# Every other weight tile of the encoders fetched through GpSimd's queue instead of SyncE's

## The edit

Of the tiles 9 to 53, the odd ones (23 tiles) are issued by GpSimd, each behind the same wait for its buffer; the even ones and all others stay on SyncE. A buffer that receives tiles from both queues has a semaphore for each, and ScalarE waits on that of the queue that brings the tile. In GpSimd's program the loads stand behind the reload of the bias rows and ahead of the gathers of the embedding rows.

```diff
+TWO_QUEUES = range(9, 3 * KT + 6)
...
+        pool_in = [sem(f"pool_in{i}") for i in range(RING)]
...
         def landed(s):
-            i, earlier = place(s)
-            return raw_in[i], 16 * (earlier + 1)
+            i, by_pool = place(s)[0], s in TWO_QUEUES[::2]
+            same = sum(place(x)[0] == i and (x in TWO_QUEUES[::2]) == by_pool for x in range(s + 1))
+            return (pool_in if by_pool else raw_in)[i], 16 * same
...
                 for s in range(RING, SPLIT):
-                    load(s)
+                    if s not in TWO_QUEUES[::2]:
+                        load(s)
...
                 pool.dma_start(rows[0:2 * ROWS, :].bitcast(F32),
                                b_split.rearrange("t m p f -> (t m) (p f)")).then_inc(rows_in, 16)
+
+                for s in TWO_QUEUES[::2]:
+                    pool.wait_ge(*used(before(s)))
+                    pool.dma_start(raw_tile(s), io["w_stream"][s]).then_inc(landed(s)[0], 16)
 
                 pool.wait_ge(ids_in, 16)
                 for i in range(NT):
```

## The computation

```python
def enc(W1, b1, g, be, W2, b2):                      # W1, W2: 2048 x 2048, float32
    h = jax.nn.gelu(_ln(x @ W1.T + b1, g, be), approximate=False)
    return (h @ W2.T + b2).reshape(Bsz, N, D)
sr = enc(er_W1, er_b1, er_g1, er_be1, er_W2, er_b2)
si = enc(ei_W1, ei_b1, ei_g1, ei_be1, ei_W2, ei_b2)
...                                                  # attention of the 4 states, rotation by int_W
f = jnp.cos(phase) * strength[..., None]
...                                                  # support, measurement, post layer
h = jnp.concatenate([z, r_x], axis=1)
h = jnp.maximum(h @ W_top1 + b_top1, 0.0)
h = jnp.maximum(h @ W_top2 + b_top2, 0.0)
y = h @ W_top3
```

## The kernel as it stood

| what | value |
|---|---|
| median of 3 runs | 406.56 us (406.24 to 438.91) |
| the profiled execution | 407.16 us, its span on the slowest core 405.1 us |
| TensorE (PE) busy | 383.4 us, 95% of the span |
| VectorE (DVE) busy | 298.5 us, 74% |
| ScalarE (ACT) busy | 270.9 us, 67% |
| GpSimd (POOL) busy | 16.8 us, 4% |
| SyncE's queue (hardware) | 14354 packets, 94.90 MB, 68.8% of 16 engines' span |
| GpSimd's queue (software) | 288 packets, 0.27 MB, 0.3% |
| splits of a tile on ScalarE (L396) | 78, 1929 ns each; 55.8 us of idle time before them, 55.6 us of it ended by a landing tile |

### One profiled run, no edit

One profiled execution on the slowest core, in us unless ns is written; L12 is line 12 of the kernel. 1 busy time (PEld: TensorE's weight loads), 2 busy tenths in 40 slices (PEclk: granted clock), 3 DMA queues, 4 the chain that ended last, 5 costly groups with the idle time before them and its releaser, 6 DMA issues. The chain is left out here.

```text
span 405.1 us, 5188 instructions; the slowest of 8 cores (399.8 to 405.1 us)
## 1 busy us (share of the span) xinstructions
PE 383.4 (95%) x2163; PEld 313.7 (77%) x2163; DVE 298.5 (74%) x285; ACT 270.9 (67%) x291; POOL 16.8 (4%) x21
## 2 busy tenths in 40 slices
PE   1889899799999999999999999999999999999997
PEld 0657577586787767877888888878888899999987
DVE  1577677867988679879657689646989668899650
ACT  3565466799858997787945797666597685343333
POOL 3001510000000000000000000003000000000000
PEclk9999999999999999999999999999999999999999
DMA  7999999999999999999399941052204249790000
GB/s 196 336 345 332 316 337 345 341 325 325 345 338 345 331 335 328 341 345 333 135 335 311 353 152 77 2 210 105 104 19 190 105 143 356 254 336 2 2 2 0
DMA packets 14665, 95.50 MB, mean 236 GB/s; under 512 B 1767, under 2 KB 1800, under 8 KB 3496
## 3 DMA queue, kind: packets, MB, share of 16 engines
q1 hardware_dynamic: 14354, 94.90, 68.8%
q0 software_dynamic: 288, 0.27, 0.3%
HBM read 95.09 MB, written 0.08 MB: 235 GB/s over the span
## 5 line engine op out<-in xcount | busy, mean ns | idle before, releaser
L674 DVE TENSOR_TENSOR w_lo<-raw,w_hi 128x2048 fp32r<-128x2048 f32 x78 | 177.8, 2290 | 51.6 <-ACT w_hi L396 51.3
L396 ACT ACTIVATE w_hi<-raw 128x2048 fp32r<-128x2048 f32 x78 | 149.9, 1929 | 55.8 <-DMA raw<-w_stream 55.6
L1085 PE MATMUL ps<-w_lo,x_hi 128*128 128x512 f32 x124 | 35.6, 408 | 4.8 <-DVE w_lo L674 4.5
L1080 PE MATMUL ps<-w_hi,x_hi 128*128 128x512 f32 x124 | 35.2, 406 | 4.0 <-ACT w_hi L396 3.9
L1085 PE MATMUL ps<-w_lo,h_hi 128*128 128x512 f32 x128 | 35.3, 398 | 1.7 <-DVE w_lo L674 1.4
L1080 PE MATMUL ps<-w_hi,h_hi 128*128 128x512 f32 x128 | 34.7, 392 | 0.0
L1085 PEld LDWEIGHTS ps<-w_lo,x_hi 128*128 128x128 f32 x124 | 22.1, 190 | 15.8 <-DVE w_lo L674 12.0
L1082 PE MATMUL ps<-w_hi,h_lo 128*128 128x512 f32 x128 | 34.3, 390 | 0.0
L1082 PE MATMUL ps<-w_hi,x_lo 128*128 128x512 f32 x124 | 34.1, 398 | 0.0
L1080 PEld LDWEIGHTS ps<-w_hi,x_hi 128*128 128x128 f32 x124 | 23.0, 192 | 12.0 <-ACT w_hi L396 5.2
L1085 PEld LDWEIGHTS ps<-w_lo,h_hi 128*128 128x128 f32 x128 | 23.2, 188 | 9.5 <-DVE w_lo L674 5.2
(11 more groups left out here) (198 smaller groups left out, 615.7 us busy)
## 6 DMA issues: line engine op xcount, KB each, us to landing
raw<-w_stream SPq DMA_DIRECT2D x78, 1024.0 KB, 10.5
head_top_x<-w_stream SPq DMA_DIRECT2D x4, 1024.0 KB, 9.4
head_meas<-w_stream SPq DMA_DIRECT2D x2, 1024.0 KB, 9.8
x_raw<-xT SPq DMA_DIRECT2D x4, 256.0 KB, 11.6
raw<-w_stream SPq DMA_DIRECT2D x4, 256.0 KB, 7.6
extra_raw<-w_stream SPq DMA_DIRECT2D x1, 1024.0 KB, 4.7
head_x<-xT SPq DMA_DIRECT2D x1, 1024.0 KB, 7.0
head_post<-w_stream SPq DMA_DIRECT2D x1, 1024.0 KB, 7.5
```

The source lines that it names most:

```text
L396: act.activation(w_tile(s)[0], raw_tile(s), ACT.Identity).then_inc(hi_done, 1)
L674: dve.tensor_tensor(lo, raw_tile(s), hi.bitcast(F32), ALU.subtract).then_inc(lo_done, 1)
L1080: pe.matmul(ps[:, base + j, :], hi[:, k, :], wh[:, j * BANK:(j + 1) * BANK], start=k == 0, stop=False)
L1085: last = pe.matmul(ps[:, base + j, :], hi[:, k, :], wl[:, j * BANK:(j + 1) * BANK], start=False, stop=False)
```

## Timing with the edit

The kernel now needs 1.2% more time.

The changed kernel took 417.41 us in the median of 4 runs (410.75 to 423.17), the kernel before 406.4 us (median of 4). In two of the four runs some cores had a lower granted clock of TensorE, and the comparison leaves such runs out: the other two, 410.75 and 411.7 us, stand to the kernel before as 1.0118 (95% interval 1.0097 to 1.014), a loss of about 4.8 us. The profiled execution took 410.75 us; its slowest core has a span of 408.6 us.

The account below looks back on a forecast made before the run. The prediction took the full DMA engines to bound the encoder stage, with TensorE nearly as tight. The kernel before, 406.6 us, plus 2 us left from late tile 9 gave about 408.5 us, between 402 and 417 us.

Parts of the forecast that it names:

- the range: Whole kernel: predicted time between 402 and 417 us.
- A second queue gives no more GB/s: Encoder stage, 60 to 185 us: engines already full at 334 to 340 GB/s, so no more rate from a second queue.
- The same bytes on the same engines, so no price for the queue itself: Encoder stage: a second queue shares the same 16 engines and moves the same bytes; no loss was counted for it.
- GpSimd's loads stand behind the bias reload and tile 9 comes late: Near 40 us: tile 9 issued at 40.2, landing near 46.5 us; TensorE waits 4 to 5 us, some 3 us new.
- The DMA engines stay busy meanwhile, and a part is won back: After tile 9: SyncE runs ahead with tiles 10, 12 and 14, leaving 2 us of loss at the stage's end.
- The feared rival, a software queue that moves large tiles worse: Following 140 us: 317 against 337 GB/s adds 9 us, about 417 us; slower by over 2% had chance 0.22.
- The gathers behind the loads cost nothing: Four table-row gathers move from 40 to near 165 us, GpSimd being free until 272.77 us: no cost.

Follow-up runs that it names:

- two other kernels with the gap: Changed kernel with only tiles 9, 11 and 13 on GpSimd's queue, 424.44 us; changed kernel with the bias reload issued behind those tiles, 424.07 us.

## Looking back

### Why the prediction was wrong

The forecast was a loss of 2 us, 408.5 us in all; the loss was 4.8 us (1.0118, 1.0097 to 1.014), and the median of all four runs, 417.41 us, lay just above the range. That a loss was forecast at all was in the main luck: it was to come from tile 9 alone, and came mostly from tiles behind it.

The main cause of the loss is the second queue on the tiles behind the first three. With all 23 tiles on GpSimd's queue, and with 32 extra matmuls that keep TensorE busy while it waits for tile 9, the kernel stood at 1.0067 (1.0042 to 1.0093) and on a second occasion at 1.0096 (1.0078 to 1.0114). With only tiles 9, 11 and 13 there, just as late, and the same matmuls, it stood at 1.0008 (0.9987 to 1.003), on another chip; each stands against the kernel before on its own chip. The difference, 0.6 to 0.9% or 2.4 to 3.6 us, is the price of the other 20 tiles on a second queue.

How they cost it is shown in part. The order changed: ScalarE's waits for tiles 15 to 53 grew from 143.1 to 162.4 us over eight cores, 2.4 us a core, with 30 us more before GpSimd's tiles and 11 us less before SyncE's. The price is not even: with those matmuls, tile 20 was split 3.4 to 3.5 us later than before the change where all 23 tiles were on GpSimd's queue and 0.6 us later where three were, and tile 51 about 4.1 and 0.5 us later, in the mean of the cores. So most of it arose where tiles 15, 17 and 19 came through GpSimd's queue, and little more with the 17 behind them.

The transfers also became slower: from 40 to 190 us the engines were busy for 148 to 150 us in each of these kernels, and a core moved 50.7 MB before the change, 49.4 MB with the 23 tiles and 50.5 MB with three. 1.3 MB at 2.95 us a MB are 3.8 us, about as much as the loss. Slower transfers can be a consequence: where three tiles alone went through GpSimd's queue and TensorE's clock stayed at 0.81, one queue needed 3.11 us a MB from 80 to 180 us. Whether the order makes the transfers slower here, or the software queue costs this by itself, no run separates. The splits themselves took no longer (1930 ns on ScalarE, 1929 before; 2288 ns for VectorE's part, 2290 before).

- **A second queue gives no more GB/s: right.** From 100 to 150 us it was 341 GB/s, 340 before, on the slowest cores. The Trainium skill (DMA: Bandwidth & Descriptors, section "Issuing engines are not separate DMA queues") says that transfers of several issuing engines run on the same 16 DMA engines, and that starting them from several saves only the time to issue; the trace agrees.
- **The same bytes on the same engines, so no price for the queue itself: this step failed.** Its price was 2.4 to 3.6 us. In one queue a tile stands behind all earlier ones; two queues are served side by side. In the trace the software queue moved 0.36 and the hardware queue 0.26 MB from 46 to 48 us. The same page (section "Queues, rings and completion order") says that a DMA engine takes turns between the queues that have work for it; the trace agrees in these 2 us. With every load issued when its buffer came free, tile 9 overtook tiles 7 and 8, ScalarE waited 4.39 and 3.47 us for them instead of 1.16 and 1.90, and the kernel still stood at 1.0081 (1.0053 to 1.0108), a part of it by a lower clock behind these waits. Where the second queue began only at tile 25, 15 tiles cost 1.0036 (1.0011 to 1.0061).
- **GpSimd's loads stand behind the bias reload and tile 9 comes late: right in kind, too small in size.** Issued at 37.6 us it was split at 47.97 us, 10.3 us later instead of the 6.2 us assumed, two tile times beside a tile of the other queue; TensorE stood still for 7.5 us on the slowest core, not 4 to 5. The term left out was the start of the queue: no packet of it moved before 41 us, 3.4 us after the issue. The kernel before had shown that a transfer on this queue is slow: GpSimd waited 7.63 us for a store of 80 KB. Nor did the tile share mainly with SyncE's: GpSimd's queue moved 1.12 MB from 44 to 48 us, SyncE's 0.26 MB. By 48 us it had moved 1.67 MB, more than tile 9's 1.05 MB, since tiles 11 and 13 were issued right behind it. The small packets of the reload were not the reason: with the reload issued behind tiles 9, 11 and 13 the split came at 46.8 us in the mean of the cores, 46.9 us without.
- **The DMA engines stay busy meanwhile, and a part is won back: the first half failed, for a reason not thought of.** From 50 to 60 us they were busy 0.80 of the time, because TensorE, at a granted clock of 0.50 behind the gap, took 5.3 us for tile 9 and gave no buffers back. With the 32 matmuls in the gap the clock stayed at 1.00, and with three late tiles the share was 1.00 and all of the delay was won back (1.0008). So the late tile alone, which was to cost 2 us, costs nothing that can be measured while the clock is kept. What the clock behind the gap costs is not fixed: the kernels with the gap filled lost 0.9 to 2.4 us less than those with it open, but their intervals overlap, and the 32 matmuls hold tile 9 up as well.
- **The feared rival, a software queue that moves large tiles worse, did not happen at the size feared:** on the slowest core 3.02 us of engine time a MB, small transfers included, against 2.95 us on the hardware queue. On 24.39 MB that is still 1.7 us.
- **The gathers behind the loads cost nothing: nothing in the trace speaks against it.** They ran from 173.96 us, and attention's first work of GpSimd came at 277.04 us.

Left open: whether a second hardware queue would pay the same price, which wasn't tried, and so whether the order or the software queue is what costs. From 60 to 70 us the kernels with a late tile 9 moved 295 to 315 GB/s in the mean of the cores at a share of 0.99 to 1.01, where the kernel before moved 343; why, no run shows.

### What to carry to other kernels

In this kernel the DMA engines were full, and a second queue added no rate and took away the order: of a ring that is consumed in order, the tiles on GpSimd's queue came late and those behind them early. Keep such a stream on one queue, or look at the waits of each queue's tiles apart, since a mean hides it. Before the first load goes through another queue, read from the profile what a transfer on that queue takes from issue to landing. The delay of one tile was won back where TensorE's clock was kept up.

### What was not expected of the hardware

On one chip TensorE's gap, while it waits for tile 9, cost far more than its length. With it open, the granted clock was 0.50 behind it and then 0.81, between TensorE's two levels of 1.2 and 2.4 GHz, on every core from about 60 to past 180 us: the changed kernel took 425.12 us there, beside 407.41 us before the change, and two other kernels with the gap did the same (424.44 and 424.07 us). With the 32 extra matmuls in the gap the same kernel took 411.72 us on that chip, at a clock of 1.00. On another chip the clock went back to 1.00 behind the open gap, at 411.56 us. What decides between the two, the runs don't show.
